# A top-k feed-forward layer: the third threshold count, paired exponentials, the flag's bank and the first gated query kinds are placed elsewhere

## What was changed

On ScalarE the third count of unit u + 3 goes ahead of the activations of unit u (between the two halves of `out_acts`, ahead of `proc_acts`, and behind `out_copy`). The exponentials of units 4 and 5 are taken together at u = 2, those of 6 and 7 at u = 4, and VectorE finds their maxima (`largest`) in the same pairs. The flags of units 0 to 8 are summed in bank 6 in place of the unit's own bank, and the wait for that unit's banks goes from `flag` into `turn`. The first group's gated kinds are computed ahead of `take(11)` in place of behind it.

```diff
+            def flag_at(u):
+                return bank[6][0:1, 0:1] if u < 9 else acc[0:1, G * (u % 2), 0:1]
...
-                        link(dve, s_chain, v.tensor_copy(missed_i[:, b:b + 1], banks(u)[0:1, 0, 0:1]))
+                        link(dve, s_chain, v.tensor_copy(missed_i[:, b:b + 1], flag_at(u)))
...
                     for u in range(UNITS - 1):
                         mark(u + 1)
-                        if NGR <= u + 3 < 2 * NGR:
+                        if u in (2, 4):
+                            largest(u + 2)
                             largest(u + 3)
                         check(u)
...
                         if u == 10:
                             kind_gate(0)
                             kind_stats(1)
+                            kind_gated(0)
                         take(u + 1)
-                    kind_gated(0)
                     row_spread(0)
                     moments(0)
                     check(UNITS - 1)
...
-                    def out_acts(u):
-                        g, to = u % NGR, u + NGR
+                    def agg_copy(u):
+                        g = u % NGR
                         for s in range(G):
                             act.wait_ge(s_agp, G * g + s + 1)
                             A_(aggT[:, u % 2, s, :], banks(u)[0:D_PV, s, 0:P], ACT.Copy).then_inc(s_ag, 1)
+
+                    def out_acts(u):
+                        g, to = u % NGR, u + NGR
                         for s in range(G):
                             act.wait_ge(s_psum, G * to + s + 1)
                             m = A_(act1[:, g, s, :], banks(u)[:, s, :], ACT.Gelu, scale=rden[:, g, s:s + 1], accum_out=total[:, to, s:s + 1])
...
                         count(ahead, 0)
                         keptT_copy(u)
                         count(ahead, 1)
-                        (proc_acts, out_acts, out_copy)[u // NGR](u)
-                        count(ahead, 2)
-                        if width(ahead) == N_PROC:
-                            proc_exp(ahead)
+                        if u // NGR == 1:
+                            agg_copy(u)
+                            count(ahead, 2)
+                            out_acts(u)
+                        elif u < NGR:
+                            count(ahead, 2)
+                            proc_acts(u)
+                        else:
+                            out_copy(u)
+                            count(ahead, 2)
+                        if u in (2, 4):
+                            proc_exp(u + 2)
+                            proc_exp(u + 3)
...
                     def flag(u):
                         pe.wait_ge(s_miss, u + 1)
+                        if u >= 9:
+                            free_set(u)
+                        for s in range(G):
+                            m = mm(flag_at(u), ones[:, 0:1], missed[:, u % 2, s:s + 1], start=(s == 0), stop=(s == G - 1))
+                        m.then_inc(s_flag, 1)
+
+                    def free_set(u):
                         if u < 10:
                             pe.wait_ge(s_acts, u + 3)
                         else:
                             pe.wait_ge(s_oc, u - 9)
-                        for s in range(G):
-                            m = mm(banks(u)[0:1, 0, 0:1], ones[:, 0:1], missed[:, u % 2, s:s + 1], start=(s == 0), stop=(s == G - 1))
-                        m.then_inc(s_flag, 1)
 
                     def turn(u, n):
                         pe.wait_ge(s_kept, u + 1)
+                        free_set(u)
```

## The computation

```python
def _L0_ffn_ref(x, input_patterns, process_input_weights, process_values, output_input_weights, output_patterns):
    K_INPUT, K_PROCESS, K_OUTPUT = (64, 128, 64)
    input_acts = _gelu(jnp.einsum('bsd,nd->bsn', x, input_patterns))            # 512 wide
    top_in_acts, top_in_idx = jax.lax.top_k(input_acts, K_INPUT)
    input_repr = jnp.zeros((B, S, n_in), dtype=x.dtype).at[bi, si, top_in_idx].set(top_in_acts)
    process_acts = _gelu(jnp.einsum('bsn,pn->bsp', input_repr, process_input_weights))   # 256 wide
    top_p_acts, top_p_idx = jax.lax.top_k(process_acts, K_PROCESS)
    sel_values = process_values[top_p_idx]
    p_weights = jax.nn.softmax(top_p_acts, axis=-1)
    agg_value = jnp.einsum('bsk,bskd->bsd', p_weights, sel_values)
    output_acts = _gelu(jnp.einsum('bsd,od->bso', agg_value, output_input_weights))      # 512 wide
    top_o_acts, top_o_idx = jax.lax.top_k(output_acts, K_OUTPUT)
    sel_patterns = output_patterns[top_o_idx]
    out = jnp.einsum('bsk,bskm->bsm', top_o_acts, sel_patterns)
    return out
...
    h = h + _L0_ffn_ref(_layernorm(h, axis=-1), ...)
    h = h + _L1_attn_ref(_layernorm(h, axis=-1), ...)   # q is gated by sigmoid(x @ Wg.T + bg)
    h = h + _L1_ffn_ref(_layernorm(h, axis=-1), ...)    # 16 experts, top 2
```

## The kernel as it stood

| what | value |
|---|---|
| measured time, median of 3 runs (range) | 714.23 us (712.92 to 716.25) |
| the profiled execution's own time, its span | 717.95 us, 716.1 us |
| share of the span: TensorE, VectorE, ScalarE, GpSimd | 71%, 55%, 50%, 40% |
| stretch 206 to 258 us: VectorE, ScalarE, TensorE busy | 38.64, 40.35, 34.43 us of 52 |
| granted TensorE clock there, over the span | 0.57, 0.806 |
| flags' matmuls (L1569) of units 1 to 6 start at | 169.88, 182.75, 194.81, 209.16, 223.79, 239.43 us |
| flags' matmuls of units 7 to 11 start at | 253.09, 266.74, 276.31, 289.64, 310.58 us |
| VectorE idle before it reads the flag (L913) of units 5 to 8 | 1.61, 4.00, 1.83, 2.28 us |
| VectorE's read of the flag of unit 9, with no idle time before it | 278.16 us |
| missed rows of unit 11 ready (L873) | 302.92 us |
| first threshold of a unit on GpSimd (L1189, L1190) | 0.19 and 0.23 us, at 267.70 and 267.98 |

### One profiled run, no edit

One profiled execution on the slowest core, in us unless ns is written; L12 is line 12 of the kernel. 1 busy time (PEld: TensorE's weight loads), 2 busy tenths in 40 slices (PEclk: granted clock), 3 DMA queues, 4 the chain that ended last, 5 costly groups with the idle time before them and its releaser, 6 DMA issues. The chain is left out here.

```text
span 716.1 us, 13973 instructions
## 1 busy us (share of the span) xinstructions
PE 505.8 (71%) x3870; PEld 410.1 (57%) x3871; DVE 392.7 (55%) x1491; ACT 359.2 (50%) x995; POOL 284.1 (40%) x461
## 2 busy tenths in 40 slices
PE   5678875537656777487888876424279999999940
PEld 1646664217543436366675665421069999999940
DVE  5225555489978769844574868454123343434415
ACT  3034432787788767336767655400045556656520
POOL 1522531554432335321321166757504444545440
PEclk9558987776975557979999988755779999999975
DMA  7400000000000000005000001113167777777319
GB/s 240 130 1 2 2 3 1 0 1 0 1 1 1 0 0 2 0 1 237 0 1 1 0 32 35 46 42 113 60 176 208 206 208 202 212 199 198 95 49 304
DMA packets 44145, 53.99 MB, mean 75 GB/s; under 512 B 9950, under 2 KB 28643, under 8 KB 43836
## 3 DMA queue, kind: packets, MB, share of 16 engines
q1 hardware_dynamic: 38332, 44.28, 21.7%
q0 software_dynamic: 4608, 8.54, 3.4%
q10 hardware_dynamic: 1152, 0.54, 0.3%
HBM read 41.56 MB, written 12.81 MB: 76 GB/s over the span
## 5 line engine op out<-in xcount | busy, mean ns | idle before, releaser
L1959 POOL DMA_INDIRECT ys_rows<-yo,dest x80 | 78.6, 983 | 100.8 <-POOLq L1956 66.2
L2040 ACT ACTIVATE hid<-acc,w1b 128x128 f32<-128x128 f32 x320 | 86.9, 383 | 57.7 <-ACTq L2037 57.6
L2092 PE MATMUL acc<-w_all,hid 128*128 x640 | 85.2, 281 | 3.1 <-PEq L2089 1.7
L2092 PEld LDWEIGHTS acc<-w_all,hid 128*128 128x128 f32 x640 | 77.5, 191 | 7.8 <-issue 5.4
L2081 PE MATMUL acc<-xT,w1b 128*128 128x128 f32 x640 | 80.2, 280 | 1.8 <-PEq L2077 1.8
L2081 PEld LDWEIGHTS acc<-xT,w1b 128*128 128x128 f32 x640 | 76.3, 195 | 3.2 <-issue 3.2
L680 POOL DMA_INDIRECT xs_rows<-xr,posi x64 | 64.2, 1003 | 27.8 <-issue 18.0
L1310 ACT ACTIVATE signs<-act,neg_t 128x512 bf16<-128x512 f32 (+1 forms) x108 | 68.7, 640 | 8.4 <-POOL neg_t L1190 4.4
L1914 DVE COPY xT<-acc 128x256 f32<-128x256 f32 x40 | 17.0, 425 | 82.1 <-DVEq L1913 82.1
L1576 PE MATMUL acc<-ident,kept 128*128 128x128 f32 x120 | 24.1, 374 | 25.4 <-DVEq L938 18.1
L2040 ACT ACT_TABLE_LOAD x6 | 7.7, 1283 | 60.5 <-ACTq L2037 60.5
(11 more groups left out here) (321 smaller groups left out, 1230.6 us busy)
## 6 DMA issues: line engine op xcount, KB each, us to landing
w1b<-in_w1b SPq DMA_DIRECT2D x80, 258.0 KB
xg<-xs_rows SPq DMA_DIRECT2D x80, 66.0 KB
w_all<-in_w SPq DMA_DIRECT2D x1, 4096.0 KB, 13.1
w_all<-ys_rows SPq DMA_DIRECT2D x16, 256.0 KB, 6.0
code_r<-in_ids SPq DMA_DIRECT2D x1, 2048.0 KB, 8.6
out<-h SPq DMA_DIRECT2D x16, 128.0 KB, 3.0
ys_rows<-yo,dest POOLq DMA_INDIRECT x80
xs_rows<-xr,posi POOLq DMA_INDIRECT x64, 2.3
```

The costliest lines, as they stand in the source:

```text
L1959: nc.gpsimd.indirect_dma_start(ys_dram[:, :], bass.IndirectOffsetOnAxis(dest[:, m, n:n + 1], 0), yo[:, m, n, :], None, bounds_check=TOPK * ...
L2040: m = nc.scalar.activation(hid[:, at, c, :], acc[:, at, c * P:(c + 1) * P], ACT.Gelu, bias=w1b[:, n, FF + c:FF + c + 1])
L2092: t = nc.tensor.matmul(acc[:, at, 0:P], hid[:, at, c, :], w2_all[:, bass.ds(row // REGION, 1), c, :].rearrange("p a c -> p (a c)"), start= ...
```

## Timing with the edit

Change in run time: -1.3%.

| | median (range, runs) | ratio to before, 95% interval |
|---|---|---|
| before | 714.3 us (712.92 to 716.25, 4) | |
| after | 704.57 us (703.29 to 704.82, 4) | 0.9866 (0.9845 to 0.9887) |
| after, once more, on another occasion | 702.02 us (699.95 to 705.27, 5), before 714.31 us | 0.9817 (0.9793 to 0.9841) |

The kernel after is faster by 9.7 us in the first measurement and by 12.3 us in the second, and the two intervals do not meet (0.9845 and 0.9841 are their near ends), so the occasion itself is worth some us. The profiled executions are 13.9 us apart (716.1 and 702.2 us), largely because that of before was a long one: 717.95 us, 3.7 us above its median.

What follows compares the result with a forecast made beforehand. Feed-forward limits alternate: VectorE, TensorE waiting for ScalarE's copies in units 4 to 7, VectorE again; the second layer is one chain. Gains of 4.9 and 4.8 us, 9.7 less about 1, give 705.5 us, 8 in 10 between 700.5 and 710.5.

Steps and rivals of the forecast that it cites:

- the hand-over: Start of the second layer: TensorE waits for unit 10's ffn copy, not the gated kinds, so `states(0)` starts 4.8 us earlier.
- the feed-forward part: Units 4 to 7, where TensorE waits for ScalarE's copies of turned weights: 4.9 us gained and handed on.
- the 1 us set aside for collisions: Second layer, one chain behind the hand-over: the sum of 9.7 us lasts, less about 1 us for new collisions.
- a risk to the gain: Lower clock behind longer idle times eats the hand-over's gain; with ScalarE held up in units 4 to 7, 718 us.
- Before the flag of unit 4 nothing was to change: Feed-forward stage up to about 208 us: VectorE limits with its work unchanged, so no gain.
- The third count was sized at 1.2 us each: Units 6 and 7: the count fills ScalarE's idle time before the first Gelu, about 1.2 us per unit, 2.4 us together.
- Unit 4 was to gain 2.5 us: Unit 4 loses the exponential ahead of it, with its 1.28 us table load: about 2.5 us.
- VectorE limits again from unit 8 on: From unit 8 VectorE is the limit again and hands the sum of 4.9 us on.
- The flags' new bank was to do nothing: Flags of units 0 to 8: the bank costs and gives nothing, as no flag waits for its banks.

## Review

### Why the prediction was right, and which terms of it were mis-sized

The forecast was 705.5 us, and 704.57 us were measured, then 702.02 us: the forecast of 8.7 us less was of the right kind and 1 to 3.6 us too small. The main cause of the gain is that the second layer's first matmuls no longer wait for a small vector operation that stood behind a long top-k selection. With that operation moved ahead and nothing else changed, the kernel took 705.61 us in place of 714.3.

That the forecast came so close is in part luck, as its errors cancel: the hand-over was put too low, and the feed-forward part, by the measured times, too high, and the 1 us set aside for collisions was not needed. Within that part the terms miss also where the sum is met. The pieces between flags (unit 0 to 4 is the time from the flag of unit 0 to that of unit 4), as mean and range over the profiles, in us:

| piece | order of before, 3 profiles | third count moved, no pairs, 2 profiles | third count and pairs moved, 5 profiles | forecast |
|---|---|---|---|---|
| unit 0 to 4 | 51.2 (50.8 to 51.5) | 50.8 (50.8 to 50.8) | 48.2 (48.2 to 48.3) | no change |
| unit 4 to 6 | 28.0 (25.9 to 30.3) | 24.5 (24.5 to 24.6) | 28.3 (27.1 to 29.7) | 2.5 less |
| unit 6 to 8 | 27.3 (27.3 to 27.3) | 25.0 (24.9 to 25.1) | 23.7 (21.6 to 27.5) | 2.4 less |
| unit 8 to 10 | 23.0 (22.8 to 23.3) | 25.1 (25.1 to 25.1) | 24.5 (23.6 to 25.1) | no change |
| unit 0 to 10 | 129.5 | 125.4 | 124.7 | 4.9 less |

The first column has the kernel before, the same with the gated kinds moved, and the same with unused matmuls at the hand-over; the profiles of the other two differ in the gated kinds and the flags' bank.

- **The hand-over, forecast at 4.8 us and measured at 6.5, was mis-sized most.** The 4.8 us came from start times: the wait for the gated kinds (6.48 us) exchanged for the wait for an ffn copy. The start did move by what was forecast: between the flag of unit 10 and `states(0)` lay 14.17 us before (289.64 to 303.81) and 9.55 us after (283.80 to 293.35), 4.6 us less. What the sum left out is the clock; the prediction named it only as a risk to the gain. The matmuls behind the wait had run at 0.65 of full speed and took 6.77 us; with the wait at 1.87 us they run at 1.00 and take 4.48 us. That this is the clock, and not the earlier start, is shown by the kernel before with 20 unused matmuls in the idle time: they still wait for the same operation of VectorE, start no earlier against the flag of unit 10, and take 4.46 us at the full clock. Over all profiles the piece from the flag of unit 10 to that of unit 11 has a mean of 20.9 us with the kinds behind the selection (20.9, 20.8, 20.8, 21.1, the one with extra matmuls left out) and 14.4 us with them ahead of it (14.0, 14.8, 14.0, 15.7, 14.0, 14.0): 6.5 us. The Trainium skill's page "TensorE: Matmul & The Clock Gate", section "What's actually happening", says that the engine passes half or all of its clock's pulses by how busy it has been; by that rule the trace agrees, as filling the idle time alone brought the full clock.
- **The clock is not certain even so.** In a second profile of the kernel after, with a wait of 1.86 us, the stretch took 6.15 us at a granted clock of 0.72. So the length of this wait does not by itself decide the clock. The same page of the Trainium skill says in that section that the number of matmuls at the lower clock at a kernel's start varies between runs of one kernel; here it is a stretch in the middle of the kernel that varies.
- **The feed-forward part was to give 4.9 us.** From the flag of unit 0 to that of unit 10 the four profiles with the old order of counts have a mean of 129.3 us (131.8, 129.1, 127.5, 128.8) and the seven with the new one 124.9 us (124.7, 125.5, 125.4, 122.4, 126.4, 124.6, 125.3): 4.4 us. By the times it is 3.6 us for the third count alone and 3.2 us for the whole part (the third count, the pairs of exponentials and the flags' bank). The sum was about right, its terms were not.
- **Before the flag of unit 4 nothing was to change**, as VectorE was taken for the limit there. With the third count and the pairs both moved this piece is 3.0 us shorter, in all five profiles alike; with either moved alone it is not (50.8 us twice, and 51.6). In unit 3, from its flag to that of unit 4, the five have 11.8 to 12.0 us at a granted clock of 1.00, and the three with the order of before 13.7 to 14.4 us at 0.75 to 0.88; TensorE's busy time for the same matmuls fell from 9.50 us before to 7.19 after.
- **The third count was sized at 1.2 us each in units 6 and 7, 2.4 us together.** By the measured times it is all of the part, with it alone 710.75 us in place of 714.3. The profile with it alone has waits of TensorE for the copies of 0.39, 1.72, 3.24 and 0.51 us in units 4 to 7, where before had 2.55, 4.16, 2.20 and 1.89. Without the pairs units 4 and 5 gain as well, 3.4 us; the error was to tie them to the exponentials only. With the pairs added they gain nothing (28.3 against 28.0 us), and units 6 and 7 gain 3.6 us on average in place of the 2.4 of the forecast, with a range from 5.7 to nothing.
- **The clock has a share in this part too, and it was left out of its sum as well.** From the flag of unit 4 to that of unit 8 TensorE was busy for 39.5 us before, at a granted clock of 0.53, for 35.2 us after, at 0.60, and for 30.6 us with the third count alone, at 0.72, with the same matmuls. But profiles with the order of before also have 36.3 us at 0.60 and 35.7 us at 0.59 there. How much of the gain is the order of ScalarE's work and how much the clock that went with it, no run tells apart.
- **Unit 4 was to gain 2.5 us from the exponentials in pairs.** The wait went, and the kernel with the pairs alone stayed at 714.16 against 714.28 us: two other units wait longer, unit 3, whose copies now stand behind two units' exponentials in place of one, by 0.74 us, and unit 5 by 0.64 us. The rest of the 2.5 us is not accounted for. The error was to count a wait that vanishes as a gain without following the work that was pushed ahead of it. ScalarE made four table loads of 1.28 us fewer, and its busy time fell from 359.2 to 354.7 us, but the kernel's time did not follow. The Trainium skill's page "ScalarE: Activation LUTs", section "What ACT_TABLE_LOAD costs", gives 2.66 us for a switch, a load and a drain. The profile of the kernel after shows no such drain: the load starts at 222.60 us, 0.1 us after the last Gelu's end (221.81 + 0.69 us), and the first exponential at 223.90, 1.30 us after the load's start.
- **VectorE limits again from unit 8 on**, as was forecast. From the flag of unit 8 to that of unit 10 the kernel before took 22.9 us (266.74 to 289.64) and after 25.1 us (258.69 to 283.80): in it the flag of unit 9 waits 1.85 us for VectorE and VectorE has no idle time but 1.09 us behind each of its reads of a flag. So 2.2 of 9.3 us that the profile had gained by unit 8 are given back, where the forecast had the whole sum handed on.
- **One us was taken off for new collisions.** There are none that show behind the hand-over: from the flag of unit 11 to the end every profile has 403.3 to 406.2 us, 405.5 before and 404.4 after.
- **The flags' new bank was to do nothing**, and did nothing that can be measured: measured side by side, 702.02 us with it and 702.95 us without.

VectorE's view of the flag's wait after, in the order of time (the missed rows of unit 9, then its marks for unit 10 and the read of the flag):

```profile
269.60 0.16 DVE L876 SCALAR_TENSOR_TENSOR missed<-least,missed 128x3 f32<-128x3 f32 x1
269.68 2.81 DVE L827 SCALAR_TENSOR_TENSOR left<-act,thr 128x512 f32<-128x512 f32 x3
272.41 0.14 DVE L916 CAST missed_i<-acc 1x1 int32<-1x1 f32 x1
```

and TensorE's flag between them:

```profile
269.81 0.29 PE L1583 MATMUL acc<-missed,ones 128*1 128x1 f32 x6 [1.85 <-DVE missed L876]
```

The flag is summed as soon as the missed rows exist, and VectorE reads it only when its own marks are done: VectorE is not idle before this read, so its own work is the limit in this unit, and an earlier copy or a faster matmul would not have brought the read forward.

### What to carry to other kernels

Where a row shows one engine waiting several us for a short operation of another (0.55 us here) that stands behind a long block in that engine's program, move the short operation ahead of the block: that single line, moved alone, gave 8.7 us, where the whole change gave 9.7 to 12.3. Add to the start times what the waiting engine's clock loses behind such a wait, read from the same instructions elsewhere in the trace at either level (6.8 against 4.5 us here). When work is regrouped to save table loads, follow what the larger group is now in front of: here one unit's wait vanished, and its neighbours' grew. And do not add up waits as a gain: the same kernel had 4.8 and 10.4 us of them in two profiles whose feed-forward stage differed by 1.7 us. Compare marks in the program's own order, such as the flags here, over several profiles.

### What the runs showed of the hardware that was not expected

Twenty matmuls whose result nobody reads, put into an idle time of 6.5 us, made the kernel faster: 708.28 against 714.3 us, with the following matmuls at a granted clock of 1.00 in place of 0.65. At their place they explain 2.3 us, and where the remaining gain lies is not shown.

One and the same kernel differs between two occasions by more than its interval suggests: the kernel after had 704.57 and 702.02 us, with intervals that do not meet, while before stayed at 714.3 us. The variant with the flags in their own banks had 700.57 and 702.95 us, with intervals that overlap. Profiles differ by over 4 us within the feed-forward stage alone where its instructions are the same (131.8 us in that of before, 127.5 us in that with the unused matmuls behind it; the granted clock there was 0.66 and 0.71), so that two single profiles may overstate a difference, as they did here with 13.9 us.
